# Folding the softmax sums before their matmul, and moving K and V's weights and head 3 in the first stage

### What does this kernel compute?

```python
def _layernorm(x, axis=-1, eps=1e-5):
    m = jnp.mean(x, axis=axis, keepdims=True)
    v = jnp.var(x, axis=axis, keepdims=True)
    return (x - m) / jnp.sqrt(v + eps)

# B, S, H = 4, 2048, 4096; 32 heads of 128, one K and V head for all of them
q = (xn @ Wq).reshape(B, S, nh, hd)
kv = xn @ Wkv
k, v = (kv[..., :hd], kv[..., hd:])
scores = jnp.einsum('bqhd,bkd->bhqk', q, k) * scale
bias = slopes[:, None, None] * rel[None, :, :]
scores = jnp.where(causal[None, None], scores + bias[None], -jnp.inf)
probs = jax.nn.softmax(scores, axis=-1)
attn = jnp.einsum('bhqk,bkd->bqhd', probs, v)
out = attn.reshape(B, S, H) @ Wo
...
q = w_q.astype(jnp.float32) - 128.0                 # w_q [4096, 4096], blocks of 32
W = (q.reshape(O, I // BLOCK, BLOCK) * scales[:, :, None]).reshape(O, I)
ffn = jnp.einsum('bsi,oi->bso', xn, W)
...
return x + attention(xn) + ffn(xn)                  # xn = _layernorm(x)
```

### What was edited?

- `split` gets a step: VectorE adds partitions 64 to 127 of the merged sums to partitions 0 to 63 (`fold`). The high parts then go to partitions 0 to 63 of `acc_hl`, and the low parts to 64 to 127, so that `unit_sum` is one matmul of 128x512 instead of two.
- `unit_sum` comes seven tiles behind a unit's last one instead of five; the reciprocals and the normalization also come two tiles later. The plan that spreads the fill counts a little more VectorE time for a folded unit.
- A weighted sum is one matmul over the tile's columns; before, columns already begun in this unit and fresh ones had matmuls of their own (`runs`).
- K and V's weights are loaded once block 7 of x has landed, ahead of head 3's panel, which now also waits for block 10. The first K and V pair is projected beside blocks 8 and 9, and head 3 beside the last pairs 6 and 7, not in one piece behind block 8.
- ScalarE loads its tables for the square root and the exponential ahead of need. The panels from number 4 on wait for block 15 instead of block 12.

```diff
@@ -137,7 +137,7 @@
         scalar = sum(0.26 + 0.107 * (b - a) for a, b, _ in t["segs"])
         vector = (0.22 if t["diag"] is not None else 0.0) + 4.4 / length
         if summed_by_vector(t["u"]):
-            vector += 0.06 + 0.135 * blocks + 1.8 / length
+            vector += 0.06 + 0.135 * blocks + 2.5 / length
         need.append(max(scalar, vector))
         own.append((2 if summed_by_vector(t["u"]) else 3) * 0.054 * blocks)
     lo, hi = 0.0, 10.0
@@ -205,7 +205,7 @@
 SEMS = ("xld00", "xld01", "xld10", "xld11", "xld20", "xld21", "bias", "masks", "ident", "wkv", "panel2", "ring0", "ring1", "ring2", "ring3", "ring4",
         "xt0", "xt1", "xr0", "xr1", "fst0", "fst1", "sc0", "sc1", "sc2", "out0", "out1",
         "ones", "eps", "bn", "std", "rcp", "xn", "xtr", "xev", "kvmm", "kvev", "vtr", "vtev",
-        "q0mm", "q0ev", "fill", "qev", "fev", "smm", "exp", "mask", "acc", "merge", "high", "low", "usum", "av", "rec", "norm", "deq", "omm",
+        "q0mm", "q0ev", "fill", "qev", "fev", "smm", "exp", "mask", "acc", "merge", "fold", "high", "low", "usum", "av", "rec", "norm", "deq", "omm",
         "oev")
 
 
@@ -252,6 +252,7 @@
         lnag = en1(nc.sbuf_tensor("lnag", [128, 4], F32))
         lnsd = en1(nc.sbuf_tensor("lnsd", [128, 4], F32))
         eps = en1(nc.sbuf_tensor("eps_s", [128, 1], F32))
+        table = en1(nc.sbuf_tensor("table_s", [128, 1], F32))
         psA_tr = en1(nc.psum_tensor("psA_tr", [128, 2048], BF16))
         psA_k = en1(nc.psum_tensor("psA_k", [128, 512], F32))
         psA_v = en1(nc.psum_tensor("psA_v", [128, 512], F32))
@@ -265,7 +266,7 @@
         expb = en2(nc.sbuf_tensor("expb", [128, ESLOTS * 512], BF16))
         recb = en2(nc.sbuf_tensor("recb", [128, 512], F32))
         acc = en2(nc.sbuf_tensor("acc", [128, 2 * 512], F32))
-        acc_hl = en2(nc.sbuf_tensor("acc_hl", [128, 2 * 512], BF16))
+        acc_hl = en2(nc.sbuf_tensor("acc_hl", [128, 512], BF16))
         xtf = en2(nc.sbuf_tensor("xtf", [128, 2 * 512], F32))
         fst = en2(nc.sbuf_tensor("fst", [128, 2 * 512], F32))
         ps_sc = en2(nc.psum_tensor("ps_sc", [128, 1024], F32))
@@ -306,16 +307,14 @@
             1: [("q", 0, 0, 1)],
             2: [("q", 0, 1, 1), ("q", 1, 0, 1), ("q", 1, 1, 1)],
             3: [("q", 0, 2, 1), ("q", 1, 2, 1), ("q", 2, 0, 2)],
-            5: [("kv", 0), ("kv", 4), ("vt", 0), ("kv", 1), ("vt", 4)],
-            6: [("kv", 5), ("vt", 1), ("kv", 2), ("vt", 5)],
-            7: [("kv", 6), ("vt", 2), ("kv", 3), ("vt", 6)],
+            4: [("kv", 0)],
+            5: [("kv", 4), ("vt", 0), ("kv", 1), ("vt", 4)],
+            6: [("kv", 5), ("vt", 1), ("kv", 2), ("vt", 5), ("q", 3, 0, 2)],
+            7: [("kv", 6), ("vt", 2), ("kv", 3), ("vt", 6), ("q", 3, 2, 2)],
             8: [("kv", 7), ("vt", 3), ("vt", 7)],
         }
 
-        between_blocks = {
-            7: [("q", 0, 3, 1), ("q", 1, 3, 1), ("q", 2, 2, 2)],
-            8: [("q", 3, 0, 2), ("q", 3, 2, 2)],
-        }
+        between_blocks = {7: [("q", 0, 3, 1), ("q", 1, 3, 1), ("q", 2, 2, 2)]}
 
         def job_matmuls(job):
             return {"kv": 64, "q": 32, "vt": 2}[job[0]]
@@ -436,12 +435,13 @@
             e.dma_start(out=panel(1), in_=panel_source(1)).then_inc(sem["ring1"], 16)
             e.wait_ge(sem["xld21"], 2 * 16)
             e.dma_start(out=panel(2), in_=panel_source(2)).then_inc(sem["panel2"], 16)
-            e.wait_ge(sem["q0mm"], q0_count(0))
-            e.dma_start(out=panel(3), in_=panel_source(3)).then_inc(ring_landed(3)[0], 16)
-            e.wait_ge(sem["xld21"], 3 * 16)
+            e.wait_ge(sem["xld11"], 3 * 16)
             e.dma_start(out=wkv[:], in_=wkv_d).then_inc(sem["wkv"], 16)
             e.dma_start(out=masks[:], in_=masks_d).then_inc(sem["masks"], 16)
-            e.wait_ge(sem["xld01"], 5 * 16)
+            e.wait_ge(sem["q0mm"], q0_count(0))
+            e.wait_ge(sem["xld11"], 4 * 16)
+            e.dma_start(out=panel(3), in_=panel_source(3)).then_inc(ring_landed(3)[0], 16)
+            e.wait_ge(sem["xld01"], 6 * 16)
             for n in range(4, 96):
                 if n == 4:
                     e.wait_ge(sem["q0mm"], q0_count(1))
@@ -537,12 +537,16 @@
 
             def split(u):
 
-                e.wait_ge(sem["merge"], n_summed[u] + 1)
-                if n_summed[u] >= 1:
-                    e.wait_ge(sem["usum"], n_summed[u])
-                e.tensor_copy(acc_hl[:, 0:512], acc[:, 0:512]).then_inc(sem["high"], 1)
-                e.wait_ge(sem["high"], n_summed[u] + 1)
-                e.tensor_tensor(acc_hl[:, 512:1024], acc[:, 0:512], acc_hl[:, 0:512],
+
+                k = n_summed[u] + 1
+                e.wait_ge(sem["merge"], k)
+                e.tensor_tensor(acc[0:64, 0:512], acc[0:64, 0:512], acc[64:128, 0:512], ALU.add).then_inc(sem["fold"], 1)
+                e.wait_ge(sem["fold"], k)
+                if k >= 2:
+                    e.wait_ge(sem["usum"], k - 1)
+                e.tensor_copy(acc_hl[0:64, :], acc[0:64, 0:512]).then_inc(sem["high"], 1)
+                e.wait_ge(sem["high"], k)
+                e.tensor_tensor(acc_hl[64:128, :], acc[0:64, 0:512], acc_hl[0:64, :],
                                 ALU.subtract).then_inc(sem["low"], 1)
 
             def reciprocal_part(u, k):
@@ -595,10 +599,10 @@
                         if after == 2:
                             merge(u)
                             split(u)
-                        elif after in (6, 7):
-                            reciprocal_part(u, 2 * (after - 6))
-                            reciprocal_part(u, 2 * (after - 6) + 1)
-                        elif after == 8:
+                        elif after in (8, 9):
+                            reciprocal_part(u, 2 * (after - 8))
+                            reciprocal_part(u, 2 * (after - 8) + 1)
+                        elif after == 10:
                             normalize(u)
                     elif LAG < after <= LAG + 4:
                         reciprocal_part(u, after - LAG - 1)
@@ -609,7 +613,7 @@
                 for ob, part in dequant_parts(T):
                     dequant(ob, part)
             e.wait_ge(sem["masks"], 16)
-            for T in range(NTILES + LAG + 6):
+            for T in range(NTILES + 11):
                 if T < NTILES and TILES[T]["diag"] is not None:
                     mask_tile(TILES[T])
                 finish_units(T)
@@ -672,6 +676,9 @@
                             q0_evac(job)
 
             e.wait_ge(sem["eps"], 1)
+
+
+            e.activation(table[:], eps[:], AF.Sqrt)
             root(0)
             for t in range(NT):
                 pair = t // 2
@@ -682,6 +689,8 @@
                 for g in range(4):
                     if g == 3 and t + 1 < NT:
                         root(t + 1)
+                    elif g == 0 and t == NT - 1:
+                        e.activation(table[:], eps[:], AF.Exp)
                     e.wait_ge(sem["xtr"], t * 4 + g + 1)
                     if t < 8:
                         dst = bass.AP(xnt, g * 8 * 1024 + t * 128, [[32 * 1024, 128], [1024, 8], [1, 128]])
@@ -839,20 +848,20 @@
                 if not summed_by_vector(u):
                     passes.append((ps_sum, ones[:]))
                 for ps, lhsT in passes:
-                    for i, (lo, hi) in enumerate(t["runs"]):
-                        ins = e.matmul(ps[:, b * 512 + lo * 128:b * 512 + hi * 128], lhsT,
-                                       expb[:, T % ESLOTS * 512 + lo * 128:T % ESLOTS * 512 + hi * 128],
-                                       start=(first and i == 0), stop=(last and i == len(t["runs"]) - 1))
+
+                    lo, hi = t["lo"] * 128, t["hi"] * 128
+                    ins = e.matmul(ps[:, b * 512 + lo:b * 512 + hi], lhsT,
+                                   expb[:, T % ESLOTS * 512 + lo:T % ESLOTS * 512 + hi],
+                                   start=first, stop=last, skip_group_check=True)
                 ins.then_inc(sem["av"], 1)
 
             def unit_sum(u):
 
                 b = u % 2
                 e.wait_ge(sem["low"], n_summed[u] + 1)
-                e.wait_ge(sem["norm"], u - 1)
-                for i in range(2):
-                    ins = e.matmul(ps_sum[:, b * 512:(b + 1) * 512], ones[:], acc_hl[:, i * 512:(i + 1) * 512],
-                                   start=(i == 0), stop=(i == 1))
+                if u >= 2:
+                    e.wait_ge(sem["norm"], u - 1)
+                ins = e.matmul(ps_sum[:, b * 512:(b + 1) * 512], ones[:], acc_hl[:], start=True, stop=True)
                 ins.then_inc(sem["usum"], 1)
 
             e.wait_ge(sem["vtev"], 8)
@@ -864,7 +873,7 @@
                 if T >= LAG:
                     weighted_sum(TILES[T - LAG])
                 for unit in UNITS:
-                    if summed_by_vector(unit["u"]) and T == unit["last"] + 5:
+                    if summed_by_vector(unit["u"]) and T == unit["last"] + 7:
                         unit_sum(unit["u"])
 
             for ob in range(32):
```

### What did one profiled run look like?

One profiled execution on the slowest core, in us unless ns is written; L12 is line 12 of the kernel. 1 busy time (PEld: TensorE's weight loads), 2 busy tenths in 40 slices (PEclk: granted clock), 3 DMA queues, 4 the chain that ended last, 5 costly groups with the idle time before them and its releaser, 6 DMA issues.

```text
span 1720.8 us, 29429 instructions; the slowest of 8 cores (1715.5 to 1720.8 us)
## 1 busy us (share of the span) xinstructions
PE 1659.7 (96%) x9051; PEld 847.8 (49%) x9051; DVE 975.3 (57%) x1757; ACT 496.5 (29%) x961; POOL 55.1 (3%) x105
## 2 busy tenths in 40 slices
PE   2798999999999999999999999999999999999999
PEld 2657755554444444444444444444444444444444
DVE  6856465667778777877877778787840000000100
ACT  2424445533333333333333333333320000000000
POOL 0000000000000000000000000000000000000000
PEclk9899999999999999999999999999999999999999
DMA  9996552344444443544444353434446776766651
GB/s 270 281 217 202 90 122 51 60 97 94 103 89 88 104 98 88 104 98 96 106 87 103 81 121 76 100 88 105 93 101 149 152 153 151 157 165 150 147 128 68
DMA packets 51414, 207.90 MB, mean 121 GB/s; under 512 B 5952, under 2 KB 10048, under 8 KB 34752
## 3 DMA queue, kind: packets, MB, share of 16 engines
q0 software_dynamic: 14256, 102.83, 35.5%
q1 hardware_dynamic: 37008, 103.18, 17.1%
HBM read 275.26 MB, written 33.55 MB: 179 GB/s over the span
## 4 chain that ended last, share of the span: by engine, by line
PE 92%; DMA 3%; DVE 3%; issue 1%; ACT 1%; DVEq 0%; SPq 0%; ACTq 0%
PE ps_q L808 46%; PE ps_o L886 26%; PE ps_sc L824 5%; PE ps_av L843 5%; DMA xblk<-x 3%; PE ps_q L760 2%; PE psA_k L747 2%; PE psA_v L747 2%; PE ps_sum L854 1%; PE psA_tr L729 1%; PE ps_sum L843 1%; DVE recb L556 1%; DVE lnst L471 0%; DVE xn_tm L490 0%; DVE ring_s L578 0%
## 5 line engine op out<-in xcount | busy, mean ns | idle before, releaser
L808 PE MATMUL ps_q<-xnt,ring_s 128*128 128x512 bf16 x3840 | 944.2, 379 | 0.0
L712 ACT ACTIVATE expb<-ps_sc,bias_s 128x128 bf16<-128x128 f32 (+3 forms) x787 | 386.0, 502 | 638.6 <-PE ps_sc L824 530.1
L808 PEld LDWEIGHTS ps_q<-xnt,ring_s 128*128 128x128 bf16 x3840 | 368.3, 98 | 361.1 <-issue 1.5
L886 PE MATMUL ps_o<-qat,ring_s 128*128 128x512 bf16 x2048 | 442.2, 379 | 0.0
L886 PEld LDWEIGHTS ps_o<-qat,ring_s 128*128 128x128 bf16 x2048 | 200.3, 98 | 241.5
L633 DVE TENSOR_TENSOR outst<-ps_o,xt_s 128x512 f32<-128x512 f32 x64 | 41.2, 686 | 397.7 <-PE ps_o L886 397.7
L556 DVE RECIPROCAL recb<-ps_sum 128x128 f32<-128x128 f32 x256 | 227.1, 925 | 24.8 <-PE ps_sum L854 23.7
L530 DVE TENSOR_TENSOR acc<-acc,expb 128x256 f32<-128x256 f32 (+3 forms) x451 | 212.2, 484 | 11.7 <-ACT expb L712 2.7
L824 PE MATMUL ps_sc<-qat,kt 128*128 128x128 bf16 (+3 forms) x700 | 211.6, 302 | 0.8 <-ACT vt L649 0.8
L843 PE MATMUL ps_av<-expb,vt 128*128 128x512 bf16 (+3 forms) x756 | 211.3, 292 | 0.0
L568 DVE TENSOR_TENSOR expb<-expb,masks_s 128x128 bf16<-128x128 bf16 x256 | 56.4, 220 | 216.8 <-ACT expb L712 215.8
(11 more groups left out here) (48 smaller groups left out, 530.9 us busy)
## 6 DMA issues: line engine op xcount, KB each, us to landing
xblk<-x SPq DMA_DIRECT2D x32, 1024.0 KB, 13.3
ring_s<-wqi POOLq DMA_DIRECT2D x32, 1024.0 KB, 9.9
ring_s<-wo POOLq DMA_DIRECT2D x32, 1024.0 KB, 11.5
ring_s<-wq POOLq DMA_DIRECT2D x31, 1024.0 KB, 10.2
xtf<-xt SPq DMA_DIRECT2D x64, 256.0 KB, 5.2
part<-fst SPq DMA_DIRECT2D x64, 256.0 KB, 4.8
xt_s<-part SPq DMA_DIRECT2D x32, 512.0 KB, 12.2
out<-outst SPq DMA_DIRECT2D x32, 512.0 KB, 11.4
```

The source lines that it names most:

```text
L712: ins = e.activation(expb[:, T % ESLOTS * 512 + a * 128:T % ESLOTS * 512 + b * 128], ps_sc[:, T % 2 * 512 + a * 128:T % 2 * 512 + b * 128] ...
L808: ins = e.matmul(ps_q[:, c * 512:(c + 1) * 512], panel(k)[:, dt * 128:(dt + 1) * 128], xnt[:, dt * 1024 + c * 512:dt * 1024 + (c + 1) * 51 ...
L886: ins = e.matmul(ps_o[:, p0 + c * 512:p0 + (c + 1) * 512], panel(n)[:, h * 128:(h + 1) * 128], qat[:, h * 1024 + c * 512:h * 1024 + (c + 1 ...
```

### How long did it take before?

| what | value |
|---|---|
| median of 3 runs | 1721.66 us |
| the profiled execution's own time | 1722.33 us |
| its span on the slowest core | 1720.8 us (other cores 1715.5 to 1719.4) |
| TensorE (PE) busy | 1659.7 us, 96% |
| VectorE (DVE) busy | 975.3 us, 57% |
| ScalarE (ACT) busy | 496.5 us, 29% |
| mean granted TensorE clock | 0.994 of full speed |
| first scores matmul (end of the first stage) | 211.05 us |
| a load of x (half a block), issue to landing | 13.3 us median |
| the load of K and V's weights, issue to landing | 25.7 us |

### What happened to the run time?

New time over old: 0.9937, so faster.

The changed kernel takes 1710.8 us (median of 5 runs; 1709.8 to 1711.13 without the run named below) against 1721.66 us (1719.32 to 1722.21): 10.9 us less, ratio 0.9937 with a 95% interval of 0.9924 to 0.995.

A forecast was written before the change was run, and what follows sets the result against it. The prediction took TensorE to bound the kernel nearly everywhere. From 1721.7 us it took 14 us for attention, added 2 us for the later reciprocals and normalization, and took 5 us for the first stage: 1705 us, range 1698 to 1713.

The forecast's parts named there:

- The main cause is the halved sum over partitions: Attention: a folded sum needs one 128x512 matmul instead of two in 47 units, so 10.3 us go.
- about what was expected, 5 us: First stage: filling TensorE's gaps around blocks 8 and 9 takes 5 us of some 8 us of losses.
- the gaps that could: First stage after 80 us: TensorE is nearly the bound, only its gaps can go, including 2.42 us waiting for xn_tm.
- about 3 us for that: First stage around blocks 8 and 9: clock at 0.83 of full, a loss of about 3 us.
- the losses that it lists: First stage: 0.85 us for a transpose group's copy, 2.42 us for xn_tm, about 3 us of clock; called some 8 us.
- the gain from the longer distance: Attention: two tiles more of distance should take away the 3.2 us that the pass reading acc_hl waited for VectorE.
- The mechanism that the prediction named: Attention: later reciprocals and normalization leave a short unit's successor but one some two tiles before writing the same PSUM half; 2 us allowed.
- The prediction called it free: Attention: 47 folds of about 0.69 us, 32 us, leave VectorE at 246 of 300 us, below TensorE.
- Merging the split passes: Attention: merging keeps the columns and saves under 1 us.
- Forecast were 12 us for this stage: Attention: about 14 us together from matmuls, acc_hl wait and merged passes, against 2 us allowed for later reciprocals and normalization.

The follow-up runs named there:

- the run named below: One of the changed kernel's five runs, in which two or more cores of a die had a lower granted clock; it took 1836.84 us.

### Why was the prediction right, and where its sum was off?

The forecast was faster, 1705 us with a range of 1698 to 1713; measured were 1710.8 us against 1721.66 us before. Of the 16.7 us expected, 10.9 came.

**The main cause is the halved sum over partitions.** TensorE bounds the attention stage, and 47 units have one 128x512 matmul less. Two kernels that differ in that matmul alone, with the same work of VectorE, had attention stages of 1063.1 and 1053.1 us: 10.0 us. The forecast had 10.3 us from 47 x 0.218 us, and the distance from one such matmul to the next is 0.216 us.

**The first stage gave about what was expected, 5 us, but partly by luck.** From block 8's first transpose to the first scores matmul it was 98.9 us before and 94.5 us after, and a kernel with the old first stage and the new attention gained 6.1 us instead of 10.9. The waits of TensorE for ScalarE's copies of transposes (2.3 us in four waits, between 80 and 140 us in the slowest core before) are gone, their time filled with K's and V's projections. The wait for VectorE's normalized block 10 did not go, though it was counted among the gaps that could: 2.42 us before, 2.65 us after. A low clock is rarer: in this part of the stage the eight cores together had 34 us at half clock (the 1.2 GHz level) before and 17 us after, in ten and in five stretches, which by the 1.6 us that a stretch costs is an estimated 1 us a core of the 4.4 us. The forecast had about 3 us for that from the slowest core alone (granted clock 0.83 between 120 and 140 us before, 1.00 after), while five of the other seven cores still show 0.91 there after. And the losses that it lists, 0.85, 2.42 and about 3 us, come to 6.3 us and not to some 8.

**The step that was off is the gain from the longer distance.** The prediction took away the 3.2 us for which the sum waited for the split parts, since the sum comes two tiles later, and allowed 2 us for the reciprocals and normalization that are also later; net, a gain of 1.2 us. In fact the distance costs 3.3 us. With sum, reciprocals and normalization as near as before and everything else of the change, the stage took 1051.3 us instead of 1054.6, and the kernel 1706.2 us against 1720.7 us of the kernel before beside it. The mechanism that the prediction named, PSUM given back too late to the unit after the next, is there, but was priced too low: by the distances from start to start, the waits at the weighted sums are 4.8 us in the changed kernel, not 2, and gone with the near distances, while the waits for the split parts are then 3.6 us. What it missed is that the late work does not only arrive late. It lands in VectorE's queue ahead of the next unit's merge, fold and split. The changed kernel's later sum covers that. With the sum alone moved back and the rest left late, the waits for the split parts were 7.1 us instead of the 3.0 us with all near, and the stage took 1061.3 us.

The Trainium skill, in "DVE: scalar operands, raw-bit mode, write accounting and state across instructions", section 5, calls VectorE's queue one in-order queue. The trace agrees: in the kernel with the sum alone moved back, the merge of a unit starts only when the other unit's normalization, of 0.68 us, is nearly out of the way, at 494.95 us behind a start at 494.35, and the split follows at 496.60.

**The fold is cheap, but not by the slack alone.** The prediction called it free because VectorE stays under TensorE's load (246 of 300 us by its sum, 242.08 measured). Without the fold the stage was 1.5 us shorter, so 32 us of VectorE's work cost 1.5: in the changed kernel the fill's matmuls (the projections put between the tiles) wait three times, 1.7 us in all, at two of them for a panel that VectorE dequantizes late, and without the fold they do not. Yet the small number in the plan that spreads the fill, 2.5 instead of 1.8 for a folded unit, was left out of the sum, and with the near distances it is worth 4.9 us: with 1.8 the waits for the split parts were 7.7 us instead of 3.0. In seven of eight cores the granted clock also fell to half right behind the longest of them, for another 1.6 us; that kernel gained 8.2 us where the one with 2.5 gained 14.5. Mean load says what fits on average, and not where a wait stands; the larger number moves fill to the short folded units.

**Merging the split passes should have saved next to nothing**, as the forecast had it (under 1 us). It was not tried alone. The starts of two passes of 128 columns are 0.056 us apart, and a pass of 512 takes 0.216 us, so 90 instructions fewer at the same columns save little.

The Trainium skill, in "TensorE: Matmul & The Clock Gate", section "Wait — 56ns, not 53.3ns?", puts the fixed cost of a matmul at the full clock at about 2.5 ns above its columns. By that, 90 passes are an estimated 0.2 us. The trace agrees with its 56 and 216 ns.

**What is left.** The parts of the attention stage add up: 10.0 us less by the matmul, 1.5 us more by the fold, and 1.1 us more by distance, plan and merged passes together (1063.1 against 1062.0 us with two matmuls and no fold); that is 7.4 us. Forecast were 12 us for this stage, so 4.6 us of the 5.8 us that the whole fell short are here. With the 4.4 us behind block 8 the sum is 11.8 us; the two profiles' spans differ by 11.6 us and the medians by 10.9 (11.2 without the run at a low clock). The slowest core sets the time, and in it block 8's first transpose came 2.0 us later in the changed kernel's profile (113.2 against 111.2 us, 108.4 to 113.2 us over the changed kernel's cores), though on the mean 0.4 us earlier; what sets it was not followed. How much of the first stage's gain is due to the weights' earlier load, the place of head 3 or the early table loads was not taken apart.

### What carries over to other kernels?

Where one engine bounds a stage and another feeds it in program order, cut the bounding engine's columns first: here one matmul in place of two, bought with 0.69 us of the other engine each, returned 10.0 us for 1.5. Do not move a whole chain of follow-up steps later to cure one wait: each step also displaces what stands behind it in its engine's queue, so place the steps one by one, and look for new waits at the buffer that the last step frees. And when an engine gets more work, give the plan that spreads filler work its new price; here that number alone was worth 4.9 us of waits, and 6.3 us of the kernel's time.

### What did the runs show of the hardware?

All eight cores ran dense matmuls for over a millisecond with a mean granted clock of 0.990 to 0.997 in the changed kernel's profile, and 512 columns took 0.216 us. The Trainium skill, in "TensorE: Matmul & The Clock Gate", Part 1, says that a die is held at 1.95 GHz once three of its cores run dense matmuls, and advises to budget that. This profile does not bear it out: with four cores of each die at work, the rate is that of the 2.4 GHz level.

A VectorE addition on 64 partitions whose inputs lie in different halves of the partitions (the fold) takes 687 ns, and one on 128 partitions (the merge, L536) 686 ns at the same 512 elements each. A subtraction on 64 partitions that writes to the other half takes 685 ns. Folding partitions in half on VectorE therefore costs as much as adding two full tiles.
